# Integer rounding in a quantisation loop, and an adapter's three partial products stacked in 48 rows

### What is the reference?

```python
gi = jnp.sum(jnp.abs(x)[..., None] <= thresholds, axis=-1)
d, zp = deltas[jnp.minimum(gi, G - 1)], zero_points[jnp.minimum(gi, G - 1)]
q = jnp.where(gi == G, 0, (jnp.clip(jnp.round(x / d) + zp, 0, 63) - zp) * d)
x = x + moe(q, gate_w, expert_w)                  # top 2 of 8 experts
base = jnp.einsum('bsi,oi->bso', x, weight) + bias
low = jnp.einsum('bsi,bri->bsr', x, lora_a[adapter_id])     # rank 16
h = base + scale * jnp.einsum('bsr,bor->bso', low, lora_b[adapter_id])
x = x + clustered(h, weight2, bias2, centroids, assignments)
```

### Which lines change?

ScalarE writes the scaled values as 32-bit integers, which rounds them, and the added constant and its removal go. VectorE reads the integers and clips them; it scales bucket 0 back itself (before: buckets 0 to 2), and ScalarE the seven others. For the adapter, the copies of the first factor's columns fill 48 columns in place of 16, so that the low product stands three times in PSUM; 48 rows hold high, high and low parts, against 48 rows of the second factor with high, low and high parts. One product over 48 rows takes the place of three over 16. The second factor's parts are stored to DRAM from another buffer by GpSimd, in two transfers, and its rows are read by three transfers in place of one.

```diff
-OWN = 3
+OWN = 1
+LOW3 = slice(CL, CL + 3 * R)
+LAST = slice(CL + 2 * R, CL + 3 * R)
+HEAD = CL + 3 * R
...
-                sp.dma_start(bwxf[LOW, :, :], b_dram[bass.ds(a * R, R), :, :]).then_inc(b_in, 16)
+                for j in range(3):
+                    sp.dma_start(bwxf[CL + j * R:CL + (j + 1) * R, :],
+                                 b_dram[bass.ds(a * R, R), j, :]).then_inc(b_in, 16)
...
             load(0, 0)
-            for j in range(1, KC):
+            load(1, 1)
+            pool.wait_ge(prod_lo, 1)
+            pool.dma_start(b_dram[:, 0:2, :], mev[:, :, :]).then_inc(b_store, 16)
+            pool.dma_start(b_dram[:, 2, :], mev[:, 0, :]).then_inc(b_store, 16)
+            pool.wait_ge(b_store, 32)
+            pool.sem_inc(m_free, 2)
+            store(0)
+            for j in range(2, KC):
                 load(j, j % 2)
                 store(j - 1)
...
-                    nc.scalar.activation(bucket[g], xa[:, b, :], ACT.Identity, bias=rnd[:, 0:1],
+                    nc.scalar.activation(bucket[g].bitcast(I32), xa[:, b, :], ACT.Copy,
                                          scale=by(par2[:, 1, :], g)).then_inc(steps_ready, 1)
...
-            def rounded(t):
-                for g in range(OWN, G):
-                    act.wait_ge(steps_ready, G * t + g + 1)
-                    nc.scalar.activation(bucket[g], bucket[g], ACT.Identity, bias=rnd[:, 1:2]
-                                         ).then_inc(ints_ready, 1)
...
-                nc.scalar.copy(lowr[LOW, 0, :], lows).then_inc(low_hi, 1)
+                nc.scalar.copy(lowr[LOW3, :], lows).then_inc(low_hi, 1)
...
-                nc.scalar.copy(heads_w[:, :, :, LOW], athf[:, :, :, bass.ds(a * R, R)]).then_inc(heads_ready, 1)
+                for part in range(2):
+                    last = nc.scalar.copy(
+                        heads_w[:, part, :, LOW3].rearrange("p k (j r) -> p k j r", j=3),
+                        athf[:, part, :, bass.ds(a * R, R)].unsqueeze(2).broadcast_to((P, KC, 3, R)))
+                last.then_inc(heads_ready, 1)
...
-                for g in range(OWN):
+                def clip(g):
                     dve.wait_ge(steps_ready, G * t + g + 1)
-                    last = V.tensor_scalar(bucket[g], bucket[g], ROUND, low(g), ALU.subtract, ALU.max)
-                    if g == OWN - 1:
-                        last.then_inc(lower_done, 1)
-                    setup(g)
+                    return V.tensor_scalar(bucket[g], bucket[g].bitcast(I32), low(g), high(g), ALU.max, ALU.min)
+
+                dve.wait_ge(steps_ready, G * t + 1)
+                V.tensor_scalar(bucket[0], bucket[0].bitcast(I32), low(0), None, ALU.max).then_inc(lower_done, 1)
+                setup(0)
                 above(1)
                 dve.wait_ge(lower_done, t + 1)
                 finish(0).then_inc(first_done, 1)
...
                 for g in range(OWN, G):
-                    dve.wait_ge(ints_ready, (G - OWN) * t + g - OWN + 1)
-                    V.tensor_scalar(bucket[g], bucket[g], low(g), high(g), ALU.max, ALU.min).then_inc(clipped, 1)
+                    clip(g).then_inc(clipped, 1)
+                    setup(g)
                     if g == OWN:
-                        above(OWN + 1)
+                        dve.wait_ge(q_free, t + 1)
+                        dve.wait_ge(first_done, t + 1)
+                        V.scalar_tensor_tensor(qrow[:, b, :], magnitude[:, b, :], by(par2[:, 0, :], 0), bucket[0],
+                                               ALU.is_gt, ALU.mult).then_inc(picked, 1)
+                        above(2)
...
-                V.tensor_scalar(lows, psg[LOW, 0:2 * P], comb[LOW, bass.ds(i, 1)], None,
+                V.tensor_scalar(lows, psg[LOW3, 0:2 * P], comb[LOW3, bass.ds(i, 1)], None,
                                 ALU.mult).then_inc(low_scaled, 1)
                 dve.wait_ge(low_hi, i + 1)
-                V.tensor_tensor(lowr[LOW, 1, :], lows, lowrf[LOW, 0, :], ALU.subtract).then_inc(low_lo, 1)
+                V.tensor_tensor(lowr[LAST, :], scT[LAST, :], lowrf[LAST, :], ALU.subtract).then_inc(low_lo, 1)
...
             def lora(b):
-                for sp_, mp in ((0, 0), (0, 1), (1, 0)):
-                    for o, lo, hi in heads(b):
-                        last = mm(o, lowr[LOW, sp_, b * P:(b + 1) * P], bwx[LOW, mp, lo:hi], False,
-                                  (sp_, mp) == (1, 0))
+                for o, lo, hi in heads(b):
+                    last = mm(o, lowr[LOW3, b * P:(b + 1) * P], bwx[LOW3, lo:hi], False, True)
                 last.then_inc(layer_done, 1)
...
-                last = three([(psg[0:CL + R, 0:2 * P], 0, 0)], lambda k, part: heads_w[:, part, k, :],
+                last = three([(psg[0:HEAD, 0:2 * P], 0, 0)], lambda k, part: heads_w[:, part, k, :],
...
-                for sp_, mp in ((0, 0), (0, 1), (1, 0)):
-                    last = nc.tensor.matmul(psg[0:CL, 0:2 * P], bwx[LOW, sp_, H:HX], lowr[LOW, mp, :],
-                                            start=False, stop=(sp_, mp) == (1, 0), skip_group_check=True)
-                last.then_inc(scoresT, 1)
+                nc.tensor.matmul(psg[0:CL, 0:2 * P], bwx[LOW3, H:HX], lowr[LOW3, :],
+                                 start=False, stop=True, skip_group_check=True).then_inc(scoresT, 1)
```

More of the change, by code:

```diff
@@ L62 @@
 SLOT1 = 2 * W2X
-ROUND = 1.5 * 2.0 ** 23
 TEMPERATURE = 0.1
@@ L93, in build @@
     y_dram = scratch("y_dram", [MT * P, H], F32)
-    b_dram = scratch("b_dram", [P, 2, HX], F32)
+    b_dram = scratch("b_dram", [P, 3, HX], F32)
     m_dram = scratch("m_dram", [P, KC, HX], F32)
@@ L121, in build @@
             par2 = over("par2", [P, 4, G])
-            rnd = over("rnd", [P, 2])
             sc = over("sc", [P, 8, E])
@@ L151, in build @@
         ath = sb("ath", [P, 2, KC, P], F32R)
-        bwx = sb("bwx", [P, 2, HX], F32R)
+        bwx = sb("bwx", [P, HX], F32R)
         split = sb("split", [P, 2, 2, KC, P], F32R)
@@ L172, in build @@
         toku = sb("toku", [P, MT], U32)
-        lowr = sb("lowr", [P, 2, 2 * P], F32R)
+        lowr = sb("lowr", [P, 2 * P], F32R)
         spare = stage[:, 2, :]
@@ L179, in build @@
         scT = spare[:, 8 * CL:12 * CL]
-        lows = scT[LOW, :]
-        heads_w = sb("heads_w", [P, 2, KC, CL + R], F32R)
+        lows = scT[LOW3, :]
+        heads_w = sb("heads_w", [P, 2, KC, HEAD], F32R)
         caccb = sb("caccb", [P, CL], BF16)
@@ L193, in build @@
         athf = ath[:, :, :, :].bitcast(F32)
-        bwxf = bwx[:, :, :].bitcast(F32)
-        lowrf = lowr[:, :, :].bitcast(F32)
+        bwxf = bwx[:, :].bitcast(F32)
+        mevr = mev[:, :, :].bitcast(F32R)
+        lowrf = lowr[:, :].bitcast(F32)
         bucket = [some[:, n, :] for n in range(4)] + [buf[:, n, :] for buf in (tin, yout) for n in range(2)]
@@ L256, in build @@
         steps_ready = sem("steps_ready")
-        ints_ready = sem("ints_ready")
         clipped = sem("clipped")
@@ L295, in build @@
         low_lo = sem("low_lo")
+        low_seen = sem("low_seen")
         layer_done = sem("layer_done")
@@ L412, in adapter_rows @@
                                   min_val=0, max_val=A - 1)
-                sp.dma_start(bwxf[LOW, :, :], b_dram[bass.ds(a * R, R), :, :]).then_inc(b_in, 16)
+                for j in range(3):
+                    sp.dma_start(bwxf[CL + j * R:CL + (j + 1) * R, :],
+                                 b_dram[bass.ds(a * R, R), j, :]).then_inc(b_in, 16)
             for b in range(2):
                 load(b, b)
-            sp.wait_ge(b_store, 16)
+            sp.wait_ge(b_store, 32)
             adapter_rows(0)
@@ L480, in _ @@
             nc.gpsimd.iota(sc[:, 5, :], [[1, A]], base=0, channel_multiplier=0, **kw).then_inc(iota_done, 1)
-            pool.sem_inc(m_free, 2)
             pool.wait_ge(setup_T, 2 + KC)
@@ L640, in _ @@
             steps(0, 0, 16, w2_item)
-            rounded(0)
             dequantised(0)
@@ L650, in _ @@
             steps(1, 1, 16)
-            rounded(1)
             dequantised(1)
             act.wait_ge(prod, 1)
-            nc.scalar.copy(bwx[:, 0, 0:H], main[:, 0, :]).then_inc(prod_hi, 1)
-            nc.scalar.copy(bwx[:, 0, H:HX], psg[:, 0:CL]).then_inc(prod_hi, 1)
+            nc.scalar.copy(mevr[:, 0, 0:H], main[:, 0, :]).then_inc(prod_hi, 1)
+            nc.scalar.copy(mevr[:, 0, H:HX], psg[:, 0:CL]).then_inc(prod_hi, 1)
             take(0)
@@ L661, in tile @@
                 logits(t - 2)
-                rounded(t)
                 dequantised(t)
@@ L684, in _ @@
             logits(NT - 1)
-            act.wait_ge(prod_lo, 1)
-            act.dma_start(b_dram, bwxf).then_inc(b_store, 16)
             act.wait_ge(prod, KC + 2)
@@ L807, in _ @@
             V.tensor_scalar(par2[:, 2, :], par[:, 2, :], -1.0, None, ALU.mult)
-            V.tensor_scalar(par2[:, 3, :], par[:, 2, :], -1.0, LEVELS - 1.0, ALU.mult, ALU.add)
-            V.memset(rnd[:, 0:1], ROUND)
-            V.memset(rnd[:, 1:2], -ROUND).then_inc(steps_known, 1)
```

(23 more changed lines are left out.)

### Where does the old version spend its time?

One profiled execution on the slowest core, in us unless ns is written; L12 is line 12 of the kernel. 1 busy time (PEld: TensorE's weight loads), 2 busy tenths in 40 slices (PEclk: granted clock), 3 DMA queues, 4 the chain that ended last, 5 costly groups with the idle time before them and its releaser, 6 DMA issues.

```text
span 1163.3 us, 14903 instructions
## 1 busy us (share of the span) xinstructions
PE 918.2 (79%) x4461; PEld 765.7 (66%) x4462; DVE 666.8 (57%) x822; ACT 552.0 (47%) x599; POOL 206.9 (18%) x200
## 2 busy tenths in 40 slices
PE   3397537456366724999999999999993799999997
PEld 2286426346255613888888888888883688778886
DVE  3989999999999968975700000600002445555443
ACT  3988999999999934232222222222223211111110
POOL 0000000000000005334332323332221111111200
PEclk9598667577576855999999999999997799999999
DMA  6721121220221074885812222442217344444310
GB/s 182 222 86 60 51 73 55 90 73 36 84 99 37 38 292 163 321 304 196 298 72 96 84 90 90 160 134 90 91 54 240 131 150 149 149 149 144 126 68 37
DMA packets 50087, 147.28 MB, mean 127 GB/s; under 512 B 15569, under 2 KB 15569, under 8 KB 49745
## 3 DMA queue, kind: packets, MB, share of 16 engines
q1 hardware_dynamic: 32640, 82.71, 20.9%
q0 software_dynamic: 12096, 44.31, 11.1%
q10 hardware_dynamic: 5328, 19.99, 4.3%
HBM read 105.77 MB, written 44.89 MB: 130 GB/s over the span
## 4 chain that ended last, share of the span: by engine, by line
PE 63%; DVE 13%; issue 10%; ACT 9%; DMA 2%; POOL 1%; SPq 1%; DVEq 0%; ACTq 0%; POOLq 0%
PE main L1187 55%; DVE qrow L838 5%; PE pst L1285 3%; PE psg L1187 2%; ACT some L588 2%; ACT tin L596 1%; PE pst L1326 1%; ACT yout L596 1%; DMA stage<-in_L_ffn_weight 1%; ACT some L602 1%; DVE some L846 1%; DVE yout L872 1%; DVE some L842 1%; DVE qrow L859 1%; DMA y_dram<-yout 1%
## 5 line engine op out<-in xcount | busy, mean ns | idle before, releaser
L1187 PE MATMUL main<-wslots,split 128*128 (+1 forms) x2976 | 739.2, 405 | 17.0 <-DVE split L886 17.0
L1187 PEld LDWEIGHTS main<-wslots,split 128*128 128x128 f32 x2976 | 544.7, 192 | 126.4 <-issue 20.3
L708 ACT COPY yout<-main 128x1024 f32<-128x1024 f32 x36 | 36.5, 1013 | 293.2 <-PE main L1187 293.2
L1044 DVE CAST wslots<-stage 128x1024 fp32r<-128x1024 f32 x48 | 41.3, 860 | 181.6 <-PE main L1187 179.8
L525 POOL TENSOR_TENSOR split<-gring,split 128x1024 fp32r<-128x1024 f32 x36 | 91.6, 2546 | 247.9 <-ACT gring L702 247.9
L1187 PE MATMUL psl<-gw,qT 128*128 128x8 f32 x256 | 42.6, 303 | 104.7 <-ACT qT L607 103.1
L1187 PEld LDWEIGHTS psl<-gw,qT 128*128 128x128 f32 x256 | 41.2, 252 | 109.5 <-ACT qT L607 107.8
L1055 DVE TENSOR_TENSOR wslots<-wslots 128x1088 fp32r<-128x1088 f32 x8 | 9.8, 1286 | 133.4 <-ACT wslots L780 133.4
L1027 DVE TENSOR_TENSOR wslots<-stage,wslots 128x1024 fp32r<-128x1024 f32 x56 | 81.8, 1465 | 3.2 <-ACT wslots L721 1.4
L831 DVE TENSOR_SCALAR mask<-stage,par 128x1024 uint8<-128x1024 f32 x112 | 83.1, 742 | 0.0
L588 ACT ACTIVATE some<-xa,rnd,par 128x1024 f32<-128x1024 f32 x64 | 74.4, 1235 | 0.0
(11 more groups left out here) (186 smaller groups left out, 1108.8 us busy)
## 6 DMA issues: line engine op xcount, KB each, us to landing
stage<-in_L_ffn_expert_w SPq DMA_DIRECT2D x56, 512.0 KB, 5.3
y_dram<-yout ACTq DMA_DIRECT2D x36, 512.0 KB, 2.6
xa<-in_x SPq DMA_DIRECT2D x16, 512.0 KB, 4.1
q_dram<-qrow SPq DMA_DIRECT2D x16, 512.0 KB, 2.9
stage<-in_x SPq DMA_DIRECT2D x16, 512.0 KB, 4.8
out<-yout SPq DMA_DIRECT2D x16, 512.0 KB, 2.6
m_dram<-mev POOLq DMA_DIRECT2D x8, 544.0 KB, 3.0
wslots<-m_dram SPq DMA_DIRECT2D x8, 544.0 KB, 4.7
```

Source lines behind the costliest of these rows:

```text
L708: nc.scalar.copy(yout[:, b, :], main[:, b, :]).then_inc(y_out, 1)
L1044: V.tensor_copy(expart(wslots, odd, 0)[:, c, :], stage[:, c % RING, :]).then_inc(exp_hi, 1)
L1187: return nc.tensor.matmul(o, l, r, start=start, stop=stop)
```

### How fast was the old version?

| | |
|---|---|
| time, median of 3 | 1165.38 us (1164.89 to 1165.56) |
| the profiled execution | 1165.19 us, span 1163.3 us |
| TensorE busy | 918.2 us (79%) |
| VectorE busy | 666.8 us (57%) |
| ScalarE busy | 552.0 us (47%) |
| GpSimd busy | 206.9 us (18%) |

### Did it help?

Run time went down by 3.1%.

The changed kernel takes 1128.88 us (median of 4 runs, 1128.58 to 1130.51) against 1165.14 us measured beside it: a ratio of 0.9691, with a 95% interval of 0.9675 to 0.9708. It is 36.3 us faster. Its profiled span is 1126.7 us against 1163.3.

The account below looks back on a forecast made before the run. It took VectorE to bound quantisation and TensorE the adapter stage: 24 + 18 = 42 us, less 3 us for the first tile and hand-overs, gives 39 us saved and 1126 us, range 1115 to 1143 us.

Parts of the forecast that it names:

- VectorE stays the limit, its saving shows in full: Quantisation: ScalarE's work falls further than VectorE's, so VectorE still sets tile length and its 24 us saving shows in full.
- The first tile: Quantisation: the first tile, tied to the weight set-up, may return less; 3 us taken off for it and the hand-overs.
- The price of one instruction: Quantisation on VectorE: 71.3 us for 96 instructions, 0.74 us each, so 32 fewer are worth 24 us.
- Adapter: 17 + 3 us, counted as 18: Last stage, TensorE: 64 fewer adapter products save 17 us, 16 fewer score products 3 us; start-up stays, so 18 us.
- The slower outcome: Quantisation: VectorE reads integers at half rate, clips cost 64 us against 42 gained, ending near 1187 us; chance of slower 0.11.
- the sum: Whole kernel: 24 us from quantisation plus 18 us from the adapter is 42 us, less 3 us: 39 us saved.
- the two terms that were too large: Quantisation's 24 us, less 3 us for the first tile and hand-overs, and the last stage's 18 us from fewer products.

### Why was the prediction right, and where its terms were off?

**The main cause.** Two stages became shorter, each by the instructions that left its full engine. Quantisation is as long as VectorE's list, and the change takes two of 26 instructions per tile off it: 18.0 us in the profile. With two mask passes per tile added to VectorE in the changed kernel the time rose to 1147.2 us, by 18.35 us, and with two passes per tile added to ScalarE, 32 us of work, it stayed at 1129.5 us. The last stage is as long as TensorE's list, and it lost 16.6 us of products, so that it became 15.5 us shorter: with the stacked products alone the kernel took 1148.0 us, 18.0 us less than before, and with the integer rounding alone 1145.4 us, 20.7 us less. The whole change is 36.3 us faster; as ratios to the kernel before, the two halves multiply to 0.968, and the whole change has 0.969.

**VectorE stays the limit, its saving shows in full.** The first half held: VectorE is busy 98% of the steady part in both kernels, and ScalarE, which lost more, sits idle. "In full" missed. The forecast had 32 instructions of 0.74 us, 24 us, less up to 3 us for the first tile and the hand-overs; 18.0 us came.

**The first tile.** The forecast let the first tile give less. In the changed kernel the first two tiles gave nothing. TensorE multiplies two weight products one after the other: it starts them when VectorE has split a block of weights behind the first tile's picks, and VectorE's pass over the merged bias, behind the second tile, waits for their end. VectorE's timeline, kernel before and then kernel after (start, length, line, and the idle time ahead with what ended it):

```profile
82.88 1.24 DVE L906 TENSOR_TENSOR bwx<-main,bwx 128x1024 fp32r<-128x1024 f32 x1
84.01 0.24 DVE L907 TENSOR_TENSOR bwx<-psg,bwx 128x64 fp32r<-128x64 f32 x1
86.98 1.22 DVE L909 TENSOR_TENSOR biasx<-main,biasx 128x1024 f32<-128x1024 f32 x1 [2.73 <-PE psl L1187]
```

```profile
81.52 1.22 DVE L896 TENSOR_TENSOR mev<-main,mev 128x1024 fp32r<-128x1024 f32 x1
82.65 0.22 DVE L897 TENSOR_TENSOR mev<-psg,mev 128x64 fp32r<-128x64 f32 x1
87.11 1.23 DVE L899 TENSOR_TENSOR biasx<-main,biasx 128x1024 f32<-128x1024 f32 x1 [4.24 <-PE psl L1177]
```

VectorE arrives at the wait 1.36 us earlier, waits 1.51 us longer, and goes on at 87.11 us instead of 86.98. The first tile alone had given 0.1 us by then: its last pick starts at 53.85 us against 53.95. In that tile VectorE also waits for ScalarE's copies of the second layer's weights, 1.02 us at 39.34 and 0.71 us at 41.99. It need not give nothing: with the integer rounding alone that pick started at 52.69 us, TensorE's two products started 1.26 us earlier than in the kernel before, and the bias pass came at 85.92 us. What the second tile saves turns into waiting either way.

**The price of one instruction.** The forecast took busy time over count, 0.74 us. Instructions of one engine that follow each other overlap, so what leaves the list is the distance from start to start. VectorE's timeline of a tile of the kernel after:

```profile
197.30 0.74 DVE L851 TENSOR_SCALAR some<-some,par 128x1024 f32<-128x1024 int32 x1
197.95 0.75 DVE L833 TENSOR_SCALAR mask<-stage,par 128x1024 uint8<-128x1024 f32 x1
198.61 1.06 DVE L844 TENSOR_SCALAR some<-some,par 128x1024 f32<-128x1024 f32 x1
199.59 0.80 DVE L848 TENSOR_SCALAR some<-some,par 128x1024 f32<-128x1024 int32 x1
200.31 1.27 DVE L862 SCALAR_TENSOR_TENSOR qrow<-stage,par,some 128x1024 f32<-128x1024 f32 x1
201.50 0.74 DVE L833 TENSOR_SCALAR mask<-stage,par 128x1024 uint8<-128x1024 f32 x1
202.17 1.52 DVE L848 TENSOR_SCALAR some<-some,par 128x1024 f32<-128x1024 int32 x2
203.61 1.52 DVE L848 TENSOR_SCALAR tin<-tin,par 128x1024 f32<-128x1024 int32 x2
205.06 1.52 DVE L848 TENSOR_SCALAR yout<-yout,par 128x1024 f32<-128x1024 int32 x2
...
240.60 0.91 DVE L851 TENSOR_SCALAR some<-some,par 128x1024 f32<-128x1024 int32 x1
```

And rows of the kernel before:

```profile
203.58 2.47 DVE L846 TENSOR_SCALAR some<-some,par 128x1024 f32<-128x1024 f32 x3
...
227.31 2.07 DVE L846 TENSOR_SCALAR some<-some,par 128x1024 f32<-128x1024 f32 x3
229.30 0.74 DVE L831 TENSOR_SCALAR mask<-stage,par 128x1024 uint8<-128x1024 f32 x1
229.96 2.25 DVE L842 TENSOR_SCALAR some<-some,par 128x1024 f32<-128x1024 f32 x3
232.13 1.28 DVE L859 SCALAR_TENSOR_TENSOR qrow<-stage,par,some 128x1024 f32<-128x1024 f32 x1
...
249.59 2.37 DVE L846 TENSOR_SCALAR some<-some,par 128x1024 f32<-128x1024 f32 x3
```

The clips follow each other every 0.72 us and the masks after 0.66 us, and two tiles start 43.30 us apart (197.30 to 240.60), where two tiles of the kernel before are 46.01 us apart (203.58 to 249.59). That is 2.71 us for four instructions, 0.68 each; from the third tile's first pass to the sixteenth's, 299.2 us before and 282.2 after make 17.0 us for 13 tiles, 1.3 us a tile or 0.65 an instruction. The rows show which price that is. In the kernel before, three lower bounds (L846) take 1.99 us until the next instruction starts, 0.66 each, and three finishing passes (L842) 2.17 us, 0.72 each. Two finishing passes go and two clips at the same 0.72 us come, so what leaves a tile is two lower bounds at 0.66 us. Fourteen tiles at 1.3 us are the 18 us.

**Adapter: 17 + 3 us, counted as 18.** TensorE is the limit there, as forecast, and the product that gives the adapter's low values costs nothing that shows for filling 112 columns instead of 80 (23.9 us against 23.7). The size was 2.5 us high: the stage gave 15.5. TensorE's timeline, the adapter's products of a tile and what follows them, kernel before and then kernel after:

```profile
961.07 1.54 PE L1187 MATMUL main<-bwx,lowr 16*128 16x512 f32 x6
962.54 1.66 PE L1187 MATMUL main<-wslots,split 128*128 128x512 f32 x6
```

```profile
966.91 0.62 PE L1177 MATMUL main<-bwx,lowr 48*128 48x512 f32 x2
967.46 1.65 PE L1177 MATMUL main<-wslots,split 128*128 128x512 f32 x6
```

Six products hold TensorE for 1.47 us until the next one starts, two for 0.55: the four that left were worth 0.92 us, 0.23 each, and the rest is paid once per row of products. The forecast had shared that rest out, 0.27 us for each of six; of two, each is busy 0.34 us (10.8 us for 32). So 14.7 us went, not 17, and 1.9 us of the scores, not 3. The Trainium skill's page "TensorE: Matmul & The Clock Gate", section "LDWEIGHTS (loading the stationary operand)", says that a weight load's time goes by its columns and not by its rows. The traces agree: the load of 48 rows by 128 columns takes 186 ns, that of 16 rows by 128 columns took 183. The product itself is about as long with 48 rows as with 16, 418 and 397 ns. So one product of 48 rows costs about as much as each of the three of 16 did.

**The slower outcome.** It needed integers to be read at half rate, on the strength of a single cast of 1.07 us on 64 partitions. The clips over integers have the floats' mean, 805 ns, so it did not happen. That cast was not a fair sample of a pass over integers: its row in the kernel before overlaps the one ahead of it.

```profile
57.54 0.59 DVE L892 TENSOR_SCALAR tri<-rowi,parti 128x128 bf16<-128x128 bf16 x1
57.59 1.07 DVE L895 CAST gring<-gring 64x1024 f32<-64x1024 int32 x1
```

The instruction ahead runs until 58.13 us and the cast until 58.66, so up to half of its 1.07 us may be waiting behind that instruction; no run tried the cast by itself. The Trainium skill's page "VectorE: DVE Perf Modes", section "Mode 2×_2P — use both read ports for one tensor", describes two elements per cycle for an operation with one source in SBUF, each port carrying a whole 32-bit element; the trace agrees as far as it goes: the clip's 805 ns are under the 1211 ns of a subtraction of two tensors of the same size.

**What the sum left out.** The stretch between the stages was 3.1 us shorter, though none of the instructions that left stood in it. It made up in part for the two terms that were too large: 18.0 + 15.5 + 3.1 against 21 + 18. That was luck: without it 33.5 us stand against the forecast of 39.

### What carries over to other kernels?

Price an instruction that leaves a full engine by the start-to-start distance of its own kind in a steady tile, not by its duration, and multiply by the tiles that are really limited by that engine: the first ones often hang on set-up. Where two engines are both near 100%, count both lists; the one that loses less sets the gain, and two passes added to each in turn show which one it is. Three short-contraction products that share a moving size can become one with stacked rows, here at 0.42 of the busy time (10.8 against 25.5 us), if the parts can be laid on different partitions without extra passes.

### What did the runs show of the hardware?

**When TensorE starts its weight products, and when its clock rises, move the first stage by about 1 us.** VectorE's pass over the bias waits for the end of the two weight products. When they start, TensorE's granted clock over the 4 us around its rise, and the start of that pass:

| kernel | products start, us | granted clock, 60 to 64 us | bias pass starts, us |
|---|---|---|---|
| integer rounding alone | 55.24 | 1.00 | 85.92 |
| kernel before | 56.50 | 0.92 | 86.98 |
| changed kernel | 56.40 | 0.86 | 87.11 |
| changed kernel, two more passes a tile on ScalarE | 56.55 | 0.82 | 87.38 |
| stacked products alone | 56.53 | 0.65 | 87.97 |
| changed kernel, two more masks a tile on VectorE | 57.46 | 0.58 | 88.75 |

TensorE had been idle for 15.5 to 17.0 us ahead of the products. In all six the clock is 0.50 to 0.52 from 56 to 60 us, the level of 1.2 GHz, and 1.00 from 64 to 90 us, the level of 2.4 GHz, and TensorE is busy all through from 60 to 84 us. The first stage ends 1.4 us later with the stacked products than without them, both ways (441.4 against 440.0 us, 422.0 against 420.6 us), and the table gives each a different reason. Stacked products alone start as those of the kernel before, and the clock rises later; the bias pass comes 0.99 us later. The changed kernel's products start 1.16 us later than those of the integer rounding alone, and its bias pass comes 1.19 us later. Why the clock rises later in some kernels was not tried, and each row is one execution.

**A second value per partition costs a VectorE pass about 0.06 us.** In the timelines above, passes over 128x1024 elements that take one value per partition beside their input follow each other 0.66 us apart (the lower bounds and masks), and those that take two 0.72 us (the finishing passes and clips), whether the input is floats or integers; single ones hold the engine longer, as the one at 198.61 us. The lower bounds and the clips both do two operations an element, so the number of operations does not account for it; no run varied this alone.

**The last store of the expert stage does not always take the same time.** GpSimd may gather only when it has landed. Timeline of the kernel before, then after, from ScalarE's issue of that store to GpSimd's first index copy:

```profile
885.24 0.38 ACTq L710 DMA_DIRECT2D y_dram<-yout  x1
...
892.86 0.18 POOL L511 COPY idx<-slotu 128x1 uint32<-128x1 uint32 x1 [24.98 <-DMA y_dram<-yout]
```

```profile
866.27 0.34 ACTq L709 DMA_DIRECT2D y_dram<-yout  x1
...
871.41 0.38 POOL L521 COPY idx<-slotu 128x1 uint32<-128x1 uint32 x1 [22.42 <-DMA y_dram<-yout]
```

7.6 us before and 5.1 us after, beside the same six loads of merged weights. From ScalarE's last copy of the expert stage to the first transpose of the last stage it is 19.1 us before and 17.0 after. The other four traces, each of one execution:

| kernel | store to index copy, us | last copy to first transpose, us |
|---|---|---|
| integer rounding alone | 6.6 | 19.4 |
| stacked products alone | 5.4 | 18.2 |
| changed kernel, two more passes a tile on ScalarE | 4.9 | 16.9 |
| changed kernel, two more masks a tile on VectorE | 6.2 | 19.1 |

The code there is that of the changed kernel in the last three rows, and they spread over 2.2 us, as much as the difference between before and after. The two traces with the old adapter are the longest, though, so whether those 2 us are scatter or in part an effect of the stacked products stays open. The other 1 us of the shorter stretch lies in the expert stage ahead of that copy: 444.1 us before, 443.1 after, and 442.8 to 443.4 in the other four; no run shows why.
